# One decoder layer on eight cores: GpSimd's sums beside the LSTM in two parts, weighing ahead of scores, a smaller last share of GpSimd

**Trace summary.** One profiled execution on the slowest core, in us unless ns is written; L12 is line 12 of the kernel. 1 busy time (PEld: TensorE's weight loads), 2 busy tenths in 40 slices (PEclk: granted clock), 3 DMA queues, 4 the chain that ended last, 5 costly groups with the idle time before them and its releaser, 6 DMA issues.

```text
span 255.2 us, 4485 instructions; the slowest of 8 cores (251.5 to 255.2 us)
## 1 busy us (share of the span) xinstructions
PE 230.7 (90%) x1441; PEld 162.9 (64%) x1441; DVE 182.6 (72%) x529; ACT 143.0 (56%) x392; POOL 108.3 (42%) x129
## 2 busy tenths in 40 slices
PE   0767874999999999999999999999999999979993
PEld 0445654477566566678777777666756665548982
DVE  2566666456878987989879869857678988981142
ACT  3346566254766766766676757756356876903020
POOL 6300000100004563666666865864459587940210
PEclk9999999999999999999999999999999999995899
DMA  4899333683000000000330020320000042020000
GB/s 86 206 279 270 95 96 94 110 235 94 14 0 0 4 3 3 15 18 1 7 29 1 2 35 0 4 31 3 0 27 11 4 16 26 0 39 0 3 5 13
DMA packets 14745, 11.98 MB, mean 47 GB/s; under 512 B 1602, under 2 KB 13570, under 8 KB 14722
## 3 DMA queue, kind: packets, MB, share of 16 engines
q1 hardware_dynamic: 14722, 11.71, 22.6%
HBM read 11.58 MB, written 0.13 MB: 46 GB/s over the span
## 4 chain that ended last, share of the span: by engine, by line
PE 69%; DVE 13%; issue 5%; DMA 5%; ACT 3%; POOL 1%; SPq 1%; POOLq 0%; DVEq 0%
PE ps L586 24%; PE ps L621 22%; PE ps L493 6%; DMA ring<-ctxT 5%; PE ps L654 3%; DVE ring L1183 3%; PE ps L553 3%; PE ps L633 2%; PE ps L686 2%; DVE run_max L1194 2%; ACT cell_t L828 2%; DVE cell_parts L1066 1%; DVE lstm_h L1073 1%; ACT gate_act L822 1%; PE ps L600 1%
## 5 line engine op out<-in xcount | busy, mean ns | idle before, releaser
L447 POOL TENSOR_TENSOR prob_sum<-prob_sum,ring 125x416 f32<-125x416 f32 (+1 forms) x75 | 85.9, 1145 | 37.8 <-ACT ring L882 21.1
L621 PE MATMUL ps<-ring,ctx_nat 125*128 125x416 f32 (+1 forms) x192 | 87.2, 546 | 0.0
L878 ACT ACTIVATE ring<-ps 125x416 f32<-125x416 f32 (+1 forms) x96 | 51.8, 540 | 27.6 <-DVE run_max L1168 20.1
L1183 DVE TENSOR_TENSOR ring<-ring,ps 125x480 f32<-125x480 f32 (+2 forms) x114 | 60.7, 540 | 0.0
L882 ACT ACTIVATE ring<-ring 125x416 f32<-125x416 f32 (+1 forms) x96 | 54.4, 571 | 7.8 <-DVE ring L1183 7.7
L586 PE MATMUL ps<-q_hi,ctxT_hi 128*125 128x416 f32 (+1 forms) x96 | 55.7, 580 | 0.0
L1168 DVE TENSOR_TENSOR run_max<-run_max,ps 125x480 f32<-125x480 f32 (+2 forms) x77 | 45.1, 586 | 6.3 <-PE ps L586 5.7
L621 PEld LDWEIGHTS ps<-ring,ctx_nat 125*128 125x128 f32 x192 | 34.6, 190 | 7.9 <-issue 3.8
L586 PE MATMUL ps<-q_lo,ctxT_hi 128*125 128x416 f32 (+1 forms) x96 | 35.3, 367 | 0.0
L586 PE MATMUL ps<-q_hi,ctxT_lo 128*125 128x416 f32 (+1 forms) x96 | 35.1, 365 | 0.0
L493 PEld LDWEIGHTS ps<-lstm_h,whh 22*20 22x20 f32 x396 | 15.0, 100 | 30.6 <-DVE lstm_h L1073 27.6
(11 more groups left out here) (144 smaller groups left out, 272.9 us busy)
## 6 DMA issues: line engine op xcount, KB each, us to landing
ctx_nat<-ctx SPq DMA_DIRECT2D x4, 750.0 KB
ring<-ctxT SPq DMA_DIRECT2D x2, 750.0 KB, 12.2
w_sb<-w SPq DMA_DIRECT2D x1, 1024.0 KB
sum_recip<-recip_mem SPq DMA_DIRECT2D x4, 208.0 KB, 6.5
ctx_nat<-ctxT SPq DMA_DIRECT2D x1, 750.0 KB, 10.2
u_sum<-ctxT SPq DMA_DIRECT2D x1, 750.0 KB, 8.9
sum_recip<-recip_mem SPq DMA_DIRECT2D x3, 240.0 KB, 6.2
ring<-wqT SPq DMA_DIRECT2D x1, 512.0 KB, 5.8
```

What stands on the lines that cost most here:

```text
L447: g.tensor_tensor(summed, kept(c - 1) if j == 1 else summed, kept(c), ALU.add).then_inc(s["prob_added"], 1)
L621: mm(u_ps(n), ctx_nat[unit(n)[1]][0:CR, j, :], kept(c), start=(j == 0), stop=(j == CH - 1)).then_inc(s["weighted"], 1)
L878: a(kept(c), score_ps(c), ACT.Copy).then_inc(s["copied"], 1)
L1183: m = v.tensor_tensor(kept(c)[:, cols], kept(c)[:, cols], ps[0:CR, max_ps(n), cols], ALU.subtract)
```

**Starting point.**

| what | value |
|---|---|
| time, median of 3 runs | 258.09 us (257.41 to 259.35) |
| profiled execution: its own time, span of its slowest core | 256.96 us, 255.2 us |
| spans of the eight cores | 254.7, 251.5, 252.4, 255.2, 251.9, 251.5, 252.7, 252.2 us |
| mean granted TensorE clock of the same cores | 0.985, 1.000, 0.999, 0.985, 1.000, 1.000, 1.000, 1.000 |
| TensorE matmul busy | 230.7 us, 90% |
| VectorE busy | 182.6 us, 72% |
| ScalarE busy | 143.0 us, 56% |
| GpSimd busy | 108.3 us, 42% |
| chain that ended last, by engine | PE 69%, DVE 13%, issue 5%, DMA 5%, ACT 3%, POOL 1% |

**Task.**

```python
def step(carry, xg_t):                       # LSTM, 56 steps, 20 units
    h, c = carry
    i, f, gg, o = jnp.split(xg_t + h @ W_hh.T, 4, axis=-1)
    c = sigmoid(f) * c + sigmoid(i) * jnp.tanh(gg)
    h = sigmoid(o) * jnp.tanh(c)
    return ((h, c), h)
...
q = (Q @ WQ).reshape(N, ql, 16, 64)
k = (K @ WK).reshape(N, kl, 16, 64)
v = (V @ WV).reshape(N, kl, 16, 64)
weights = softmax(einsum('nqhk,nlhk->nhql', q, k) / 8.0, axis=3)
attn = einsum('nhqk,nkhv->nqhv', weights, v).reshape(N, ql, 1024) @ WO + bO
...
expert_idx = jnp.argmax(x @ W_router, axis=-1)
h = gelu(einsum('th,ehi->tei', x, W1) + b1)
y = einsum('te,tei->ti', one_hot(expert_idx, 4), h) @ Wo + bo + x
return layer_norm(y, ln_gamma, ln_beta)
...
x = x + lstm_attention(layernorm(x))
x = x + cross_attention(layernorm(x), ctx, ctx)
x = x + ffn(layernorm(x))
```

**Patch.** Eight things change together. Beside the LSTM steps GpSimd's add of a chunk is cut at column 288: the first part waits for the state as before, the second for the cell of the next step. In a round TensorE weighs ahead of the scores. GpSimd's share of the last unit's sum ends at chunk 4 and not at chunk 6, so VectorE adds six chunks behind the loop and not four. The sums of the last unit follow the last weighing. The reciprocal of the last unit but one is taken two rounds earlier. Behind the loop one expert's product comes ahead of the spreading of the reciprocals, and all four bias products of the first half ahead of the projection. The first half's projection and what follows it in the loop come one round later. At the start three weight loads have a semaphore each. The line of semaphore names is left out.

```diff
@@ -50,7 +50,9 @@
 AHEAD = 4
 PAIRED = 8
 BATCHED = 6
-LAST_POOL = 7
+
+CUT = 288
+LAST_POOL = 5
 
 
 def decoder_layer(nc, d):
...
@@ -191,7 +193,7 @@
 
         STEP_AT = {(2 * n if n < PAIRED else n + PAIRED): T[0] + AHEAD + n for n in range(T[1] - AHEAD)}
         P = T[1] - AHEAD + PAIRED
-        F = UNITS // 2 * CH + WEIGH_LAG + 9
+        F = UNITS // 2 * CH + WEIGH_LAG + 10
 
 
 
@@ -229,7 +231,7 @@
 
         SUMS_AT = {CH * (n + 1) + WEIGH_LAG + 1: n for n in range(SENT)}
 
-        INVERT_AT = {k + (4 if n == SENT - 1 else 1): n for k, n in SUMS_AT.items()}
+        INVERT_AT = {k + (2 if n == SENT - 1 else 1): n for k, n in SUMS_AT.items()}
         TAKE_AT = {k + (9 if n == SENT - 2 else 8): n for k, n in SUMS_AT.items() if n < SENT - 1}
 
         def unit(n):
@@ -319,9 +321,9 @@
                 sp.dma_start(resid[0:NT[h], h, :], d["x"][B * OFF[h]:B * OFF[h] + NT[h], :]).then_inc(s[f"x_in{h}"], 16)
                 if h == 0:
 
-                    sp.dma_start(wih[:], d["w_ih"]).then_inc(s["lstm_in"], 16)
-                    sp.dma_start(whh[:], d["w_hh"]).then_inc(s["lstm_in"], 16)
-                    sp.dma_start(headT[:], d["w_head"]).then_inc(s["lstm_in"], 16)
+                    sp.dma_start(wih[:], d["w_ih"]).then_inc(s["wih_in"], 16)
+                    sp.dma_start(whh[:], d["w_hh"]).then_inc(s["whh_in"], 16)
+                    sp.dma_start(headT[:], d["w_head"]).then_inc(s["head_in"], 16)
             for tile, name in ((wqT, "wqT"), (wkT, "wkT")):
                 sp.dma_start(tile, d[name].rearrange("(f p) n -> p f n", p=128)).then_inc(s["qk_in"], 16)
             for n in range(2):
@@ -444,7 +446,15 @@
                     need(pool, "sums_ps", n - 1)
                 else:
                     need(pool, "prob_added", (CH - 1) * n + j - 1)
-                g.tensor_tensor(summed, kept(c - 1) if j == 1 else summed, kept(c), ALU.add).then_inc(s["prob_added"], 1)
+                before, parts = kept(c - 1) if j == 1 else summed, (slice(None),)
+                if c + EXP_LAG + 2 in STEP_AT and c + EXP_LAG + 2 > WEIGH_LAG + 2:
+
+                    parts = (slice(0, CUT), slice(CUT, None))
+                for part in parts:
+                    if part.start:
+                        need(pool, "cell_step", 2 * STEP_AT[c + EXP_LAG + 2] + 2)
+                    m = g.tensor_tensor(summed[:, part], before[:, part], kept(c)[:, part], ALU.add)
+                m.then_inc(s["prob_added"], 1)
 
             for step in PREP_POOL.values():
                 prepare(0, step)
@@ -676,14 +686,14 @@
 
             def hidden_bias(h, n):
                 pe.wait_ge(s["chosen_done"], h + 1)
-                mm(hidden_ps(h, n), b1_sb[32 * n:32 * n + E, :], chosen[32 * n:32 * n + E, h, 0:NT[h]], start=True, stop=False, skip_group_check=True)
+                mm(hidden_ps(h, n), b1_sb[32 * n:32 * n + E, :], chosen[32 * n:32 * n + E, h, 0:NT[h]], start=(h == 1 or n > 0), stop=False, skip_group_check=True)
 
             def experts(h, n, which=range(E)):
 
                 for e in which:
                     if h and n == 0:
                         need(pe, "masked", 2 + e // 2)
-                    m = mm(hidden_ps(h, n), w1_sb[:, e, 128 * n:128 * (n + 1)], masked[h][:, e, :], start=False, stop=(e == E - 1), skip_group_check=True)
+                    m = mm(hidden_ps(h, n), w1_sb[:, e, 128 * n:128 * (n + 1)], masked[h][:, e, :], start=(h == 0 and n == 0 and e == 0), stop=(e == E - 1), skip_group_check=True)
                 if E - 1 in which:
                     m.then_inc(s["expert_ps"], 1)
 
@@ -757,11 +767,13 @@
                 if k in STEP_AT:
                     lstm_step(STEP_AT[k])
                 beside(k, 0)
+
+                if k >= WEIGH_LAG:
+                    weigh(k - WEIGH_LAG)
                 if j == 2 and n == 1:
                     spread_max(0)
                 if k < SLOTS:
                     scores(k)
-
                 if j == 1 and 0 < n <= UNITS:
                     turn_max(n - 1)
                 if j == 2 and 1 < n <= UNITS:
@@ -771,24 +783,21 @@
                 if k in FILLED_ROUNDS:
                     fill(1, WARM_BANK[1])
                 beside(k, 1)
-                if k == END - 1:
-                    sums(UNITS - 1)
-                if k >= WEIGH_LAG:
-                    weigh(k - WEIGH_LAG)
                 beside(k, 2)
+            sums(UNITS - 1)
+            need(pe, "copied", SLOTS)
+            experts(0, 0, (0,))
             spread_recip()
-            need(pe, "copied", SLOTS)
-            hidden_bias(0, 0)
-            experts(0, 0)
+            need(pe, "u_taken", UNITS - 1)
+
+            for n in range(MB):
+                hidden_bias(0, n)
+            experts(0, 0, (1, 2, 3))
             for n in range(4):
                 project(1, n)
-            hidden_bias(0, 1)
             experts(0, 1)
-            need(pe, "u_taken", UNITS - 1)
-            hidden_bias(0, 2)
             experts(0, 2)
             turn_tokens("3", xn3, 1, FFN_BANK)
-            hidden_bias(0, 3)
             experts(0, 3, (0, 1))
             logits(1)
             experts(0, 3, (2, 3))
@@ -1289,10 +1298,12 @@
 
             dve.wait_ge(s["x_in0"], 16)
             moments("1", resid, 0, 1e-5)
-            dve.wait_ge(s["lstm_in"], 48)
+            dve.wait_ge(s["wih_in"], 16)
             scale_gates(wih, 1.0)
             scale("1", resid, xn1, 0)
+            dve.wait_ge(s["whh_in"], 16)
             scale_gates(whh, 0.5)
+            dve.wait_ge(s["head_in"], 16)
             need(dve, "cleared", 2)
             scale_heads()
             for t in range(T[0]):
```

More of the change, by code:

```diff
@@ L173, in decoder_layer @@
         s = {name: stack.enter_context(nc.semaphore("s_" + name)) for name in (
-            "x_in0 x_in1 lstm_in rows_in qk_in vo_in ctxT_in0 ctxT_in1 ctxT_in2 ctxT_in3 nat_in0 nat_in1 nat_in2 nat_in3 ffn_in out_stored "
+            "x_in0 x_in1 wih_in whh_in head_in rows_in qk_in vo_in ctxT_in0 ctxT_in1 ctxT_in2 ctxT_in3 nat_in0 nat_in1 nat_in2 nat_in3 ffn_in out_stored "
             "filler_made cleared identity_made ident_r_made ident_b_made ones_made minus_made indices_made index_step far_step hidden_made rel_step "
```

**Outcome.** Slower: a run takes 1.9% more time than it did.

The changed kernel takes 263.07 us (262.18 to 263.80) against 258.09 us before. The ratio is 1.0189, with a 95% interval of 1.0095 to 1.0283: the change makes the kernel slower by about 5 us. In some executions the cores of one die run slower, and the ratio leaves these out (of the changed kernel the one of 263.80 us). The forecast was 257.4 us.

The account below looks back on a forecast made before the run. The prediction took TensorE to bound the loop and VectorE to set the end behind it. Terms -0.3 - 0.5 + 0.5 + 1.5 - 1.3 - 0.6 summed to -0.7 us, giving 257.4 us, range 254.4 to 259.9.

Parts of the forecast that it names:

- The step that failed: Loop, weighing ahead of scores: exponential's deadline one set of scores earlier, TensorE waits 0.2 us in two or three units, +0.5 us.
- the way to slower that the prediction named: Every unit's first weighing waits for its exponential, VectorE's longer list adds a second clock drop: 260.8 us; over 1% slower: 0.13.
- LSTM rounds: Loop beside the LSTM: freeing VectorE's small cell operations from GpSimd gives 0.3 us at most over all rounds.
- The start: Kernel start: the three semaphores give nothing, since the chain runs through a context transfer of 12.66 us.
- The projection a round later: First half's projection in the loop: one round's delay removes its 0.5 us wait for its last input.
- VectorE's list behind the loop: Behind the loop: VectorE's list ends 1.5 us later, from a start about 0.8 later and a similar wait for the sums.
- TensorE behind the list: Behind the sums: TensorE saves the weighing of 0.91 us and 0.4 by an expert in the reciprocal's shadow, 1.3 counted.
- The clock: Ahead of the sums: a shorter gap may keep the granted clock up on cores 0 and 3, gaining 0.6 us.

**Why the prediction was wrong.**

The main cause of the 5 us is that TensorE weighs ahead of the scores without giving the exponentials more time. With that order alone put into the kernel before, it took 261.95 us against 257.77; with it alone taken out of the changed kernel, 254.78 us; with weighing still ahead but of a chunk one round older, 255.03 us.

The step that failed was the size of this term. The prediction said that the order moves the exponential's deadline (the time by which its weighing needs it) forward by one set of scores and that TensorE would wait 0.2 us in two or three units, 0.5 us in all. That weighings would wait for their exponentials was right; how far the deadline moves, and what the order costs in waits, was not. On a core at full clock the loop from first to last scores grew from 152.9 to 158.8 us, and with the scores first again and all else as changed it was 153.0, so the order costs 5.8 us of it. 0.8 is a weighing that slid ahead of the last scores; some 5 us are waits, for the 0.5 forecast. Some 3.5 of them are waits for exponentials, for as much came back beside that 0.8 when the weighed chunk was one round older. The other 1.5 stayed with the older chunk. There token turns, transposes of normed tokens at the head of a round, waited 1.9 us for VectorE, where in the kernel before they had not waited; the prediction had no term for them. None of this could be made up, for TensorE had no idle time in the loop to give: before the change it was busy for 40.00 of the 40 us from 120 to 160.

The deadline moved further than one set of scores. At the start of the last unit but one the exponential was done 0.45 us ahead of its weighing before the change (200.91 and 201.36). Less one set of scores, 0.65 us, that leaves TensorE 0.2 us short, which is the figure forecast. It was 0.56 us short (ready at 206.82, exponential done at 207.38), after the weight loads of the two weighings before had stood 0.20 and 0.46 us too. The likely reason is read from the program's order and was not measured by itself: the weighing moves ahead by a set of scores, and the scores, from which VectorE and ScalarE work, move back by a weighing. Counted from the scores that is a whole round, 1.46 us here (0.65 for the scores and 0.81 for the weighing). It fits that one round more for the exponential took away all waits for it, with 0.22 us to spare at the same place.

Nor did the waits keep to the starts of units. In the changed kernel weighings wait six times for their exponential. On a core at full clock three of the six come in the rounds behind the turn of a unit's maximum, two behind the taking of a result (the longest, 0.7 us, with steps of the feed-forward layer beside it) and one behind the splitting of the second half's queries: all places where VectorE has extra work. Only the two behind a result are a unit's first weighing. Even the way to slower that the prediction named, a wait at every unit's first weighing and a second clock drop, was put at 260.8 us, 2.3 short of the measured time.

The other terms, one by one:

- LSTM rounds, 0.3 us gain at most. (The forecast had them start 1.75 to 1.79 us apart; in the trace those without an extra product start 1.74 to 1.80 apart.) The small first cell operation did become free of GpSimd, but the add's second part came too late once: a copy waited for it, the cell's activation behind the copy, and an LSTM step 0.6 us. With the add in one part that wait was gone and the loop was 0.9 us shorter; with the split kept and the scores first again the wait was there, so it is the split's and not the order's. So this part costs; its sign was missed.
- The start, no gain. It held: the first scores start at 57.3 us in both kernels on the compared cores.
- The projection a round later, 0.5 us gain. It held: the 0.5 us wait is gone. With the new order alone, without that delay, it was 1.4 us.
- VectorE's list behind the loop (the last unit's adds and the add that joins them to GpSimd's sum) ends 1.5 us later, 0.8 by later scores and as much by the earlier reciprocal. It held: 0.8 lie in the loop, and from the last scores to the end of the list it takes 17.8 us for 17.0, of which VectorE stood 0.85 at that reciprocal. The reciprocal costs this only together with the new order: with the scores first again it did not wait, and the list took 17.1 us. The two added adds cost nothing, since each add now takes 0.67 us and none 1.45.
- TensorE behind the list, 1.3 us gain. It held, with 1.6 us from that joining add to the end at full clock (24.3 to 22.7).
- The clock, 0.6 us gain. It missed: TensorE's wait ahead of the sums stayed at 1.4 us, six cores and not two show a mean granted clock under 0.995 in the profiled execution (three to six in other executions of the kernel before), and the slowest core lagged the fastest by 4.1 us, before by 3.7.

On VectorE beside GpSimd, the Trainium skill's page "SBUF — State Buffer", section "Who interferes with whom", says that a VectorE instruction with two inputs in SBUF contends with a GpSimd instruction that reads SBUF. The traces agree: adds of two SBUF tiles took 1.45 us beside GpSimd and 0.67 alone, while subtractions with one input in PSUM took 0.64 to 0.65 with GpSimd's adds beside them.

The rows could have warned more. Ahead of the change the slack at that one unit's start was 0.45 us, a round is 1.46 us, and TensorE is the engine that the whole loop follows. With so little to spare, waits were to be expected wherever VectorE has extra work, and not at the starts of two or three units.

**What to carry to other kernels.**

Swapping two steps of a pipelined loop on the engine that bounds it changes no work, but it moves deadlines both ways: one step comes earlier by the length of the step that it overtook, and the overtaken step comes later by the length of the other. An operand that is made from the overtaken step's results can lose the sum of both. Subtract that sum from the smallest slack in each stage of the loop, not one length from a typical slack; where it turns negative, take the operand from one round earlier in the same edit. And when eight edits come together, test the one that touches the bounding engine alone: here the seven others together made the kernel 1.1% faster, about half of it on cores at full clock, and with the eighth it was 1.9% slower.

**What the runs showed of the hardware.**

Splitting GpSimd's add moved the contention and did not remove it. Lines of VectorE from 78 to 110 us, first the kernel before (core 3), then after (core 0); the columns behind the bar are busy us and mean ns:

```profile
L1066 DVE SCALAR_TENSOR_TENSOR cell_parts<-gate_act 20x8 f32<-20x8 f32 x15 | 4.3, 288 | 2.7 <-ACT gate_act L820 2.3
L1073 DVE SCALAR_TENSOR_TENSOR lstm_h<-gate_act,cell_t 20x4 f32<-20x4 f32 x16 | 2.5, 154 | 0.2 <-ACT cell_t L828 0.2
```

```profile
L1082 DVE SCALAR_TENSOR_TENSOR lstm_h<-gate_act,cell_t 20x4 f32<-20x4 f32 x15 | 3.9, 261 | 1.2 <-ACT cell_t L837 1.2
L1075 DVE SCALAR_TENSOR_TENSOR cell_parts<-gate_act 20x8 f32<-20x8 f32 x15 | 2.4, 161 | 1.9 <-ACT gate_act L829 1.4
```

The first cell operation fell from 288 to 161 ns, and the state rose from 154 to 261, now that GpSimd's second part runs beside it (at 86 us the part from 86.28 to 86.75 and the state from 86.47 to 86.76). With the add in one part and all else as changed they took 281 and 154.

The clock at the end differs between cores that do the same work at the same time. Windows of the kernel after, core 0 and core 3, from the joining add on; the seventh figure behind the stretch is the granted clock:

```profile
233.90:245.00 11.10, 9.93 (x88) 9.34 (x88) 3.84 (x10) 2.84 (x6) 1.41 (x3) 1.00 0.00 1
```

```profile
233.90:245.00 11.10, 10.26 (x65) 9.85 (x66) 2.57 (x5) 2.23 (x4) 0.00 (x0) 0.69 0.01 1
```

Both had waited 1.4 us for the same add before. Core 0 kept its clock and did 88 products in the stretch. On core 3 the granted clock was 0.50, the lower of its two levels (1.2 GHz of 2.4), from 237 to 241 us; it did 65 products and ended 3.2 us later (259.8 for 256.6). The slowest core sets the time, so part of each kernel's time is this draw.
